# Second attention in head pairs on two row groups of TensorE, maxima over two PSUM banks in one VectorE operation, masks of the local attention on VectorE

## The chip, the cores and the metric

The kernel runs on one core of a Trainium2 chip. The metric is the device time in microseconds of one execution. TensorE is PE below, VectorE DVE, ScalarE ACT, GpSimd POOL, SyncE SP.

## The reference

Four layers follow each other on x of shape (32, 512, 256), each as x + layer(layernorm(x)): a local attention block, a mixture of experts, a second attention with a linear position bias, and the same mixture again.

```python
def _L0_attn_a_ref(x, ...):            # 16 heads of 16, buckets of 64 queries
    ...
    kc = jnp.concatenate([kp, kb], axis=2)          # the bucket before and the own one
    scores = jnp.einsum('bnihd,bnjhd->bnhij', qb, kc) * scale
    mask = (j < BUCKET) | (j - BUCKET <= i)
    scores = jnp.where(mask, scores, -jnp.inf)
    attn = jax.nn.softmax(scores, axis=-1)
    ...                                             # projection, layernorm, gelu MLP

def _L0_attn_b_ref(x, Wq, bq, Wk, bk, Wv, bv, Wo, bo):
    ...
    scores = jnp.einsum('bqhd,bkhd->bhqk', Q, K) * scale        # 512 x 512, no mask
    scores = scores + _alibi_bias(S, H, x.dtype)[None]          # slope[h] * (k - q)
    attn = jax.nn.softmax(scores, axis=-1)
    out = jnp.einsum('bhqk,bkhd->bqhd', attn, V).reshape(B, S, D)
    return out @ Wo + bo

def _L0_ffn_ref(x, expert_embeddings, first_linear, second_linear):
    ...                                             # 8 experts, top 2, capacity 2048 rows each
    inter = jax.nn.relu(jnp.einsum('ech,eih->eci', tokens, first_linear))
    out = jnp.einsum('eci,ehi->ech', inter, second_linear)
```

## The kernel before

The program has four stages behind each other: `phase_local` (local attention), `phase_experts`, `phase_alibi` (second attention) and `phase_experts` again. The two attention stages are software pipelines over the 32 batch elements. A period i works on several of them at once: F (layernorm, transposes, q and k of element i + 2), S (the maxima of the scores of i + 1), A (scores, exponentials and products of i), O (normalisation, projection, output of i - 1) and C (routing of i - 2). The order is written out by hand for each engine, in units u: 32 in the second attention, 49 in the local one.

Softmax needs the maximum of each query's scores ahead of the transposed scores. So each score is computed twice. The maxima jobs (S) put queries on the partitions and keys on the columns, and DVE reduces a bank to one column of `nm` (line 1503 in the second attention, line 724 in the local one). `nm` is transposed on PE (job mT, lines 1598 to 1603 and 890 to 895), copied by ACT into `mT` and brought by a DMA of SP (lines 1320 to 1322, 486 to 488) into one more row of the stacked queries `QS`. The score matmul (A) then yields score minus maximum, with keys on the partitions, and ACT takes the exponential (line 1441, 635).

q and k are kept as a high and a low float32r part. `QS` and `KS` stack them along the partitions (`stack_half`, line 355, 12 DMAs for half of the heads), so that one matmul over the rows gives hi·hi + hi·lo + lo·hi. In the second attention a matmul runs over 102 or 103 rows: 48 for each head of a pair, those of the other head being zero in `QS`, and six or seven for the bias and the maximum.

Second attention on PE, in unit u (lines 1644 to 1678): two score matmuls of 512 columns into banks 0 and 1 (line 1654), each after ACT has freed its own bank; in odd units the eight matmul records of the products with V, in four column groups of the array (line 1581); the maxima jobs, 64 a period, two or three in most units (line 1667), on banks 2, 3 and 4 in turn; and at most one other job of the list `MISC` (line 1245), on banks 6 and 7 in turn. Bank 5 holds the products. A job waits until its bank's last job was drained: v, n and y by DVE, the transposes tT, nT, zT and mT by ACT, and qk by ACT (line 1462) and then DVE (line 1513).

Local attention: a maxima job (lines 851 to 862) writes the mask by a bf16 matmul with the identity (line 857, 384 columns) into a bank, adds two matmuls of 192 columns, one for each head (line 860), and DVE reduces both in one operation (line 724). There are 32 jobs a period: 16 in units 0 to 39, and two in each of units 40 to 47, between the MLP's matmuls (lines 937 and 870). Jobs use banks 2 and 3 in turn.

Experts: 32 chunks of 512 rows a stage. PE computes h (24 matmuls, line 1213), transposes the next chunk's rows, waits for all four drained parts of h (lines 1218 and 1219; ACT makes the high half, DVE the low one, line 1169) and does 48 matmuls with w2 (line 1226).

## Time and profile before

| What | us |
|---|---|
| three timed runs | 6672.74, 6685.22, 6697.23 |
| median | 6685.22 |
| profiled execution | 6668.44 |
| its span, first to last instruction | 6666.5 |
| PE busy / share of the span | 6141.6 / 92% |
| DVE | 3655.0 / 55% |
| ACT | 2777.8 / 42% |
| POOL | 1645.9 / 25% |

Busy time counts a matmul from its issue to its modelled end, with the pipeline behind it. Where matmuls follow closely they overlap, so the busy share says that PE has work, not at what rate; rates are read from the distance between starts. The mean granted clock of the span is 0.962 of 2.4 GHz.

### The profile page before, as it was taken

The page shows a single profiled execution, that of the slowest core. Times are in us where ns is not written, and L with a number is a line of the kernel's source. Part 1 is how long each engine was busy: PE and PEld are TensorE (multiplying, and loading weights), DVE is VectorE, ACT ScalarE, POOL GpSimd, SP SyncE. Part 2 cuts the span into 40 slices and gives each one's busy share as a digit, 9 for nine tenths or more (in the row PEclk, how much of TensorE's full clock was granted, in tenths as well). Part 3 has the DMA queues.
Part 4 walks back from the last instruction along what each step waited for, and adds up shares of the span by engine and source line. Part 5 has one row for each costly group of instructions (what it writes and reads, how often), then busy time and mean ns, then how long its engine had stood idle before and what let it go on. Part 6 is the DMA issues. An engine that isn't in the chain of part 4 may idle for free. (4 is left out here: it accounts for less than half of the span.)

```text
span 6666.5 us, 114056 instructions
## 1 busy us (share of the span) xinstructions
PE 6141.6 (92%) x35584; PEld 3964.3 (59%) x35584; DVE 3655.0 (55%) x9499; ACT 2777.8 (42%) x5345; POOL 1645.9 (25%) x1492
## 2 busy tenths in 40 slices
PE   4999999999999999987985999999999999999698
PEld 2666666666666666656873555555555555554587
DVE  3444444444444444433445677777777777775344
ACT  1333334333333333332331555555555555555233
POOL 1122222222222222122441122222222222221344
PEclk7999999999999999988997999999999999999799
DMA  8544455444445544403665455555555444442354
GB/s 202 112 100 97 97 107 109 98 100 96 93 86 95 96 92 87 77 20 95 141 124 92 92 102 98 100 101 99 100 100 93 85 83 83 86 84 45 76 97 86
DMA packets 480213, 638.12 MB, mean 96 GB/s; under 512 B 59693, under 2 KB 301763, under 8 KB 479654
## 3 DMA queue, kind: packets, MB, share of 16 engines
q1 hardware_dynamic: 418048, 562.49, 42.5%
q0 software_dynamic: 61632, 68.47, 5.9%
q8 instruction: 341, 5.59, 0.4%
q14 instruction: 192, 1.57, 0.1%
HBM read 342.27 MB, written 320.34 MB: 99 GB/s over the span
## 5 line engine op out<-in xcount | busy, mean ns | idle before, releaser
L1503 DVE TENSOR_REDUCE b_nm<-b_bank 128x1 f32<-128x512 f32 x2048 | 1296.4, 684 | 463.5 <-PE b_bank L1667 442.6
L1441 ACT ACTIVATE b_pr<-b_bank 128x512 f32<-128x512 f32 x2048 | 1109.4, 595 | 708.8 <-PE b_bank L1654 695.1
L724 DVE TENSOR_REDUCE l_nm<-l_bank 128x2 f32<-128x384 f32 x1024 | 542.6, 552 | 965.8 <-PE l_bank L860 911.2
L1654 PE MATMUL b_bank<-b_QS,b_KS 103*128 103x512 f32 x2048 | 852.5, 481 | 34.3 <-issue 21.3
L1667 PE MATMUL b_bank<-b_KS,b_QS 102*128 102x512 f32 x2048 | 770.3, 448 | 77.3 <-DVE b_nm L1503 51.3
L635 ACT ACTIVATE l_pr<-l_bank 128x384 f32<-128x384 f32 (+2 forms) x1280 | 531.2, 424 | 637.5 <-PE l_bank L833 627.9
L1667 PEld LDWEIGHTS b_bank<-b_KS,b_QS 102*128 102x128 f32 x2048 | 365.4, 193 | 661.3 <-issue 443.5
L1581 PE MATMUL b_bank<-b_pr,b_VP 128*32 128x512 f32 x4096 | 569.0, 629 | 0.2 <-ACT b_oT L1429 0.2
L1654 PEld LDWEIGHTS b_bank<-b_QS,b_KS 103*128 103x128 f32 x2048 | 374.8, 195 | 256.2 <-ACT b_pr L1441 140.3
L833 PE MATMUL l_bank<-l_QS,l_KS 97*128 97x384 f32 (+2 forms) x1280 | 522.4, 415 | 0.0
L937 PE MATMUL l_bank<-l_nT,l_w 128*128 128x512 f32 x1024 | 492.4, 604 | 18.1 <-issue 10.7
L623 ACT ACTIVATE l_parts<-l_bank,l_bf 128x512 f32<-128x512 f32 x256 | 175.9, 687 | 760.7 <-PE l_bank L937 760.6
L860 PE MATMUL l_bank<-l_KS,l_QS 96*128 96x192 f32 x2048 | 491.8, 336 | 0.5 <-issue 0.5
L870 PE MATMUL l_bank<-l_w,l_parts 128*128 128x256 f32 x2048 | 479.2, 380 | 0.0
L870 PEld LDWEIGHTS l_bank<-l_w,l_parts 128*128 128x128 f32 x2048 | 390.0, 190 | 148.9 <-issue 107.7
L831 PE MATMUL l_bank<-l_mask_k,l_identb 128*128 128x384 bf16 (+2 forms) x1280 | 388.7, 304 | 48.5 <-issue 17.7
L1226 PE MATMUL e__bank<-e_w2p,e_h 128*128 128x256 f32 x3072 | 383.1, 284 | 49.3 <-DVE e_h L1169 49.3
L1226 PEld LDWEIGHTS e__bank<-e_w2p,e_h 128*128 128x128 f32 x3072 | 371.8, 191 | 62.9 <-issue 62.9
L860 PEld LDWEIGHTS l_bank<-l_KS,l_QS 96*128 96x128 f32 x2048 | 380.7, 200 | 24.4 <-issue 2.6
L857 PE MATMUL l_bank<-l_mask_q,l_identb 128*128 128x384 bf16 x1024 | 348.4, 340 | 43.8 <-DMA l_KS<-d_k_parts 21.1
L1213 PE MATMUL e__bank<-e_xT,e_w1p 128*128 128x512 f32 x1536 | 364.7, 394 | 12.5 <-DVE e_xT L1158 12.5
L281 POOL DMA_INDIRECT d_queue<-b_z,b_idx x256 | 253.2, 989 | 443.8 <-DVE b_idx L245 361.1
(230 smaller groups left out, 8881.3 us busy)
## 6 DMA issues: line engine op xcount, KB each, us to landing
l_QS<-d_q_parts SPq DMA_DIRECT2D x384, 128.0 KB, 7.7
l_KS<-d_k_parts SPq DMA_DIRECT2D x384, 128.0 KB, 8.0
b_QS<-d_q_parts SPq DMA_DIRECT2D x384, 128.0 KB, 7.0
b_KS<-d_k_parts SPq DMA_DIRECT2D x384, 128.0 KB, 7.5
e_x<-d_queue SPq DMA_DIRECT2D x64, 520.0 KB, 4.1
d_q_parts<-l_parts SPq DMA_DIRECT2D x64, 512.0 KB, 2.7
d_k_parts<-l_parts SPq DMA_DIRECT2D x64, 512.0 KB, 2.7
d_q_parts<-b_parts SPq DMA_DIRECT2D x64, 512.0 KB, 2.7
```

Of the source, the lines that this page charges most:

```text
L635: A.activation(pr[0:nk, slot % 2, 2 * e:2 * e + 2, 0:nq], bank[e][0:nk, 0:2 * nq].rearrange("p (h q) -> p h q", h=2), ACT.Exp).then_inc(fr ...
L724: V.tensor_reduce(nm[:, t, 2 * hp:2 * hp + 2], bank[at][:, 0:2 * QW].rearrange("p (h k) -> p h k", h=2), AX.X, ALU.max, negate=True).then_ ...
L833: M.matmul(to, KS[p][0:STACK + 1, hp, kt * P:kt * P + nk], QS[p][0:STACK + 1, 2 * hp:2 * hp + 2, q0:q1], start=False, stop=True).then_inc( ...
L860: ins = M.matmul(bank[at][:, e * QW:(e + 1) * QW], QS[p][0:STACK, 2 * hp + e, t * P:(t + 1) * P], KS[p][0:STACK, hp, t * P:t * P + QW], st ...
L870: ins = M.matmul(bank[5 + q][:, t % 2 * C:(t % 2 + 1) * C], G[m % 4][:, t * P:(t + 1) * P], w2[:, m, :], start=m == 0 and t % 2 == 0, stop ...
L937: ins = M.matmul(to[:], w1[:, c, k * P:(k + 1) * P], nT[:, c, :], start=c == 0, stop=c == CT - 1)
L1226: ins = M.matmul(bank[k][:, t % 2 * C:(t % 2 + 1) * C], h[:, hp, m, t * P:(t + 1) * P], w2[at][:, wp, m, :], start=(m, hp, wp) == parts[0] ...
L1441: A.activation(pr[:, slot % 2, 2 * (u % 2) + s, :], bank[k][:], ACT.Exp).then_inc(free[k], 1)
L1503: V.tensor_reduce(nm[:, t, h:h + 1], bank[at][:], AX.X, ALU.max, negate=True).then_inc(free[at], 1)
L1581: ins = M.matmul(outputs[32 * s:32 * s + 32, :], VP[p][:, kt, HG * g + s, :], pr[:, slot % 2, s, :], start=kt == 0, stop=kt == TT - 1)
L1654: M.matmul(bank[k][:], KS[p][0:ROWS + 1, 2 * g + e, kt * P:(kt + 1) * P], QS[p][0:ROWS + 1, HG * g + 2 * e + s, :], start=True, stop=True) ...
L1667: M.matmul(bank[at][:], QS[1 - p][0:ROWS, h, t * P:(t + 1) * P], KS[1 - p][0:ROWS, h // 2, :], start=True, stop=True).then_inc(full[at], 1)
```

## The change

Second attention. A pair of heads is split over the rows: head 0 on partitions 0 to 52, head 1 on 64 to 116, each with its own 48 rows, four rows of bias and one for the maximum (`of_parity`, `stack_pairs`). `QS` shrinks from 16 heads to 8 pairs and needs no zeros. The two matmuls of a pair read different row halves and write different banks. The maxima of a pair go to two banks side by side (2 and 3, or 4 and 5), and one DVE reduction takes both: 32 jobs a period for 64. The scores wait for both banks 0 and 1 before the first of two matmuls. The products' bank becomes 6, and all other jobs use bank 7. Maxima stand ahead of the products in a unit.

Local attention. The mask matmul goes. DVE adds the mask and takes the maximum in `tensor_tensor_reduce`, once for each head; the sign is turned in ACT's copy of mT. Experts: the wait for h is split into its four parts.

```diff
+def stack_pairs(sp, QS, KS, half, bounce, sem):
+    by_head = {k: v.rearrange("s (f a e d) n -> s f e d a n", f=2, e=2, d=HD) for k, v in bounce.items()}
+    for blk, (q, k) in enumerate(((0, 0), (0, 1), (1, 0))):
+        for e in range(2):
+            to = P // 2 * e + HD * blk
+            for dst, name, part in ((QS, "q", q), (KS, "k", k)):
+                sp.dma_start(dst[to:to + HD, 4 * half:4 * half + 4, :].bitcast(F32), by_head[name][part, half, e]).then_inc(sem, 16)
...
-                    copy(n, ("mT", 0), mT[:, :], NH // 2)
+                    copy(n, ("mT", 0), mT[:, :], NH // 2, scale=-1.0)
...
-                    V.tensor_reduce(nm[:, t, 2 * hp:2 * hp + 2], bank[at][:, 0:2 * QW].rearrange("p (h k) -> p h k", h=2),
-                                    AX.X, ALU.max, negate=True).then_inc(free[at], 1)
+                    apart(dve, S["dve_passed"])
+                    for e in range(2):
+                        of_head = bank[at][:, e * QW:(e + 1) * QW]
+                        ins = V.tensor_tensor_reduce(of_head, of_head, mask_q[:], 1.0, -3e38, ALU.add, ALU.max,
+                                                     nm[:, t, 2 * hp + e:2 * hp + e + 1])
+                    ins.then_inc(free[at], 1)
...
-            M.matmul(bank[at][:, 0:2 * QW].rearrange("p (h k) -> p h k", h=2), identb[:],
-                     mask_q[:].unsqueeze(1).broadcast_to([P, 2, QW]), start=True, stop=False)
             for e in range(2):
                 ins = M.matmul(bank[at][:, e * QW:(e + 1) * QW], QS[p][0:STACK, 2 * hp + e, t * P:(t + 1) * P],
-                               KS[p][0:STACK, hp, t * P:t * P + QW], start=False, stop=e == 1)
+                               KS[p][0:STACK, hp, t * P:t * P + QW], start=True, stop=True)
...
-            for m in range(IT):
-                pe.wait_ge(free[J.bank(("h", m))], J.drained(n, ("h", m)))
             for t in range(TT):
...
                 for m, hp, wp in parts:
+                    if t == 0 and (hp, wp) == PASSES[0]:
+                        pe.wait_ge(free[J.bank(("h", m))], J.drained(n, ("h", m)))
...
-    JM = Turns([(job, 6 + n % 2) for n, (_, job, _) in enumerate(MISC)])
-    JS = Turns([(("s", n), 2 + n % 3) for n in range(2 * UNITS)])
+    JM = Turns([(job, 7) for _, job, _ in MISC])
+    JS = Turns([(("s", n), 2 + 2 * (n % 2)) for n in range(NPAIR * TT)])
...
-        sp.dma_start(QS[buf][ROWS:ROWS + 1, 8 * f:8 * f + 8, :].bitcast(F32), mT[f][:, :].bitcast(F32)).then_inc(m_in[f], 16)
+        for e in range(2):
+            at = FIRST[e] + ROWS
+            sp.dma_start(QS[buf][at:at + 1, 4 * f:4 * f + 4, :].bitcast(F32), mT[f][4 * e:4 * e + 4, :].bitcast(F32)).then_inc(m_in[f], 16)
...
-        V.memset(QS[1][:].bitcast(F32), 0.0)
-        V.memset(KS[1][:].bitcast(F32), 0.0)
...
-                    V.tensor_reduce(nm[:, t, h:h + 1], bank[at][:], AX.X, ALU.max, negate=True).then_inc(free[at], 1)
+                    V.tensor_reduce(nm[:, k % TT, to:to + 5:4], both[at][:], AX.X, ALU.max, negate=True).then_inc(free[at], 1)
...
                     for s in range(2):
+                        pe.wait_ge(free[JA.bank(("st", 2 * u + s))], JA.turn(i, ("st", 2 * u + s)))
+                        apart(pe, S["pe_passed"])
+                    for s in range(2):
                         k = JA.bank(("st", 2 * u + s))
-                        pe.wait_ge(free[k], JA.turn(i, ("st", 2 * u + s)))
-                        M.matmul(bank[k][:], KS[p][0:ROWS + 1, 2 * g + e, kt * P:(kt + 1) * P],
-                                 QS[p][0:ROWS + 1, HG * g + 2 * e + s, :], start=True, stop=True).then_inc(full[k], 1)
+                        M.matmul(bank[k][:], of_parity(KS[p], s, ROWS + 1)[:, 2 * g + e, kt * P:(kt + 1) * P],
+                                 of_parity(QS[p], s, ROWS + 1)[:, 2 * g + e, :], start=True, stop=True).then_inc(full[k], 1)
+                for k in max_jobs(u) if "S" in on_now else ():
+                    hp, t = k // TT, k % TT
...
+                    for s in range(2):
+                        ins = M.matmul(both[at][:, s, :], of_parity(QS[1 - p], s, ROWS)[:, hp, t * P:(t + 1) * P],
+                                       of_parity(KS[1 - p], s, ROWS)[:, hp, :], start=True, stop=True)
+                    ins.then_inc(full[at], 1)
```

## Rows read from the trace of the kernel before

**Rows 1.** Busy time and granted clock, by stretches: local attention, then second attention.

```profile
core 0: us, PE busy (x) PEld busy (x) DVE busy (x) ACT busy (x) POOL busy (x), PEclk, DMA share, GB/s
60.00:2900.00 2840.00, 2714.64 (x17664) 1822.41 (x17664) 1322.51 (x3962) 1057.23 (x2135) 610.28 (x629) 0.98 0.50 100
3700.00:6100.00 2400.00, 2306.53 (x11403) 1245.55 (x11395) 1732.79 (x4057) 1282.68 (x2416) 517.46 (x496) 0.97 0.49 92
```

**Rows 2.** Timeline of TensorE, second attention: start us, us busy, engine, line, count.

```profile
4600.07 0.60 PE L1620 MATMUL b_bank<-b_ident,b_oT 128*128 128x128 f32 x4
4643.13 0.62 PE L1654 MATMUL b_bank<-b_QS,b_KS 103*128 103x512 f32 x2
...
4657.08 0.99 PE L1654 MATMUL b_bank<-b_QS,b_KS 103*128 103x512 f32 x2
4658.01 1.07 PE L1581 MATMUL b_bank<-b_pr,b_VP 128*32 128x512 f32 x8
4659.00 0.50 PE L1667 MATMUL b_bank<-b_KS,b_QS 102*128 102x512 f32 x1
...
4678.37 0.60 PE L1620 MATMUL b_bank<-b_ident,b_oT 128*128 128x128 f32 x4
```

**Rows 3.** Waits of TensorE's weight loads, second attention: us in total, times, longest.

```profile
PEld b_bank L1667 <- DVE b_nm L1503: 133.0, 261, 1.4
PEld b_bank L1654 <- ACT b_pr L1441: 108.1, 364, 0.7
```

**Rows 4.** Groups by line and shape, whole span: busy us, mean ns, idle before.

```profile
L1503 DVE TENSOR_REDUCE b_nm<-b_bank 128x1 f32<-128x512 f32 x2048 | 1296.4, 684 | 463.5 <-PE b_bank L1667 442.6 <-issue 12.7
L1441 ACT ACTIVATE b_pr<-b_bank 128x512 f32<-128x512 f32 x2048 | 1109.4, 595 | 708.8 <-PE b_bank L1654 695.1
...
L1462 ACT ACTIVATE b_parts<-b_bank,b_bqk 128x512 fp32r<-128x512 f32 x128 | 88.0, 688 | 307.7 <-PE b_bank L1616 307.7
L1513 DVE SCALAR_TENSOR_TENSOR b_parts<-b_bank,b_bqk,b_parts 128x512 fp32r<-128x512 f32 x128 | 96.3, 752 | 198.5 <-ACT b_parts L1462 198.5
...
L724 DVE TENSOR_REDUCE l_nm<-l_bank 128x2 f32<-128x384 f32 x1024 | 542.6, 552 | 965.8 <-PE l_bank L860 911.2 <-PE l_bank L901 26.4 <-issue 12.7
L761 DVE TENSOR_TENSOR l_rows<-l_bank,l_sums 128x256 f32<-128x256 f32 x128 | 54.3, 424 | 4.4
L1146 DVE TENSOR_TENSOR e_won<-e_x,e_slots 128x4 f32<-128x4 f32 x64 | 9.9, 155 | 0.0
```

**Rows 5.** Timeline of ScalarE and VectorE in the second attention.

```profile
4643.56 1.08 ACT L1441 ACTIVATE b_pr<-b_bank 128x512 f32<-128x512 f32 x2 [1.31 <-PE b_bank L1654]
4643.63 3.05 DVE L1503 TENSOR_REDUCE b_nm<-b_bank 128x1 f32<-128x512 f32 x5
...
4684.10 0.18 DVE L236 TENSOR_TENSOR b_prod<-b_o,b_rank 128x32 f32<-128x32 f32 x1
4685.90 0.25 DVE L1537 RECIPROCAL b_sums<-b_bank 128x16 f32<-128x16 f32 x1
```

**Rows 6.** Timeline of TensorE in the local attention.

```profile
1465.51 1.08 PE L901 MATMUL l_bank<-l_wqkv,l_hT 128*64 128x256 f32 x4
...
1520.93 0.33 PE L857 MATMUL l_bank<-l_mask_q,l_identb 128*128 128x384 bf16 x1
...
1521.30 0.34 PE L857 MATMUL l_bank<-l_mask_q,l_identb 128*128 128x384 bf16 x1
...
1556.16 1.08 PE L901 MATMUL l_bank<-l_wqkv,l_hT 128*64 128x256 f32 x4
```

**Rows 7.** Timeline of one chunk of the second expert stage.

```profile
6287.06 5.63 PE L1213 MATMUL e__bank<-e_xT,e_w1p 128*128 128x512 f32 x24
6292.53 1.03 PE L160 MATMUL e__bank<-e_ident,e_x 128*128 128x128 f32 x8
6293.35 0.69 DVE L1169 SCALAR_TENSOR_TENSOR e_h<-e__bank,e_h 128x512 fp32r<-128x512 f32 x1 [0.67 <-ACT e_h L1113]
6294.30 5.99 PE L1226 MATMUL e__bank<-e_w2p,e_h 128*128 128x256 f32 x48 [0.74 <-DVE e_h L1169]
```

More of the change, by code:

```diff
@@ L1250, in phase_alibi @@
     AT = {job: u for u, job, _ in MISC}
-    JM = Turns([(job, 6 + n % 2) for n, (_, job, _) in enumerate(MISC)])
-    JS = Turns([(("s", n), 2 + n % 3) for n in range(2 * UNITS)])
+    JM = Turns([(job, 7) for _, job, _ in MISC])
+    JS = Turns([(("s", n), 2 + 2 * (n % 2)) for n in range(NPAIR * TT)])
     JA = Turns([(("st", n), n % 2) for n in range(2 * UNITS)])
-    JO = Turns([(("o", g), 5) for g in range(NG)])
+    JO = Turns([(("o", g), 6) for g in range(NG)])
     def max_jobs(u):
-        first, last, jobs = 8, 3, NH * TT
+        first, last, jobs = 8, 3, NPAIR * TT
         rest = UNITS - first - last
@@ L1263, in before, with column, of_parity @@
             busy = min(v, first) + max(0, v - (UNITS - last))
-            return 3 * busy // 2 + (jobs - 3 * (first + last) // 2) * min(max(0, v - first), rest) // rest
-        done = (before(u), before(u + 1))
-        return range(*done)
+            return 3 * busy // 4 + (jobs - 3 * (first + last) // 4) * min(max(0, v - first), rest) // rest
+        return range(before(u), before(u + 1))
+    def column(hp, e):
+        return 8 * (hp // 4) + 4 * e + hp % 4
+    def of_parity(stack, e, rows):
+        return stack[FIRST[e]:FIRST[e] + rows]
     def sb(name, shape, dt=F32):
         return ctx.enter_context(nc.sbuf_tensor("b_" + name, shape, dt))
-    bank, full, free = banks(nc, ctx, used, "b")
-    outputs = bank[5]
+    both = {n: ctx.enter_context(nc.psum_tensor(f"b_bank{n}", [P, 2, 512], F32)) for n in (2, 4)}
+    bank = {n: ctx.enter_context(nc.psum_tensor(f"b_bank{n}", [P, 512], F32)) for n in (0, 1, 6, 7)}
+    full, free = ([semaphore(nc, used, f"b_{what}{n}") for n in range(8)] for what in ("full", "free"))
+    outputs = bank[6]
     ident = sb("ident", [P, P])
@@ L1288, in phase_alibi @@
     parts = [sb(f"parts{n}", [P, 2, T], F32R) for n in range(2)]
-    QS, KS = ([sb(f"{n}{p}", [P, heads, T], F32R) for p in range(2)] for n, heads in (("QS", NH), ("KS", NPAIR)))
+    QS, KS = ([sb(f"{n}{p}", [P, NPAIR, T], F32R) for p in range(2)] for n in ("QS", "KS"))
     VP = [sb(f"VP{p}", [P, TT, NH, 2 * HD]) for p in range(2)]
@@ L1388, in _ @@
         for p in range(2):
-            pool.dma_start(KS[p][STACK:ROWS + 1, :, :], a["c_alibi_k"]).then_inc(S["casts"], 16)
-            pool.dma_start(QS[p][STACK:ROWS, :, :], a["c_alibi_q"]).then_inc(S["casts"], 16)
+            for e in range(2):
+                k0 = FIRST[e] + BIAS
+                pool.dma_start(KS[p][k0:k0 + 5, :, :], a["c_alibi_k"][e]).then_inc(S["casts"], 16)
+                pool.dma_start(QS[p][k0:k0 + 4, :, :], a["c_alibi_q"][e]).then_inc(S["casts"], 16)
         chain_f = Chain(S["poolF_own"], pool, 1, S["pool_passed"])
@@ L1428, in copy_group @@
             act.wait_ge(S["pv_done"], TT * (NG * s + g + 1))
-            A.activation(oT[:, g, :], outputs[:], ACT.Copy).then_inc(free[5], 1)
+            A.activation(oT[:, g, :], outputs[:], ACT.Copy).then_inc(free[6], 1)
         def period(i, p, on_now):
@@ L1578, in products @@
             if kt == 0:
-                pe.wait_ge(free[5], JO.turn(i, ("o", g)))
+                pe.wait_ge(free[6], JO.turn(i, ("o", g)))
             for s in range(HG):
@@ L1598, in extra @@
             elif kind == "mT":
-                s, last = (i + 1, 31) if k == 0 else (i, 63)
+                s, last = (i + 1, 15) if k == 0 else (i, 31)
                 for q in (last - 1, last):
@@ L1660, in period @@
                         products(i - 1, 1 - p, NG * TT - 1)
-                for k in max_jobs(u) if "S" in on_now else ():
-                    at, h, t = JS.bank(("s", k)), k // TT, k % TT
-                    if k % 32 == 0:
-                        pe.wait_ge(stacked[k // 32], 16 * HALF_DMAS * (i + 2))
-                    pe.wait_ge(free[at], JS.turn(i + 1, ("s", k)))
-                    M.matmul(bank[at][:], QS[1 - p][0:ROWS, h, t * P:(t + 1) * P], KS[1 - p][0:ROWS, h // 2, :],
-                             start=True, stop=True).then_inc(full[at], 1)
                 if u in todo:
```

42 lines of the change are left out of this document (21 added, 21 removed).

## The prediction

> **What bounds the kernel now.** I read busy time and clock by stretches first [rows 1]. TensorE (PE) is busy 2714.64 of 2840 us in the local attention and 2306.53 of 2400 us in the second attention, at a granted clock of 0.98 and 0.97, which is the 2.4 GHz level almost throughout. VectorE (DVE) has 1322.51 and 1732.79 us there, ScalarE (ACT) 1282.68 us in the second. So PE's queue sets both stages, but in the second one its slack is thin: a period (one batch) is 4678.37 - 4600.07 = 78.3 us [rows 2], and the waits show already that DVE holds up the weight loads of the maxima for 133.0 us and ACT those of the scores for 108.1 us [rows 3]. With 2400 / 78.3 = 30.7 periods these are 4.3 and 3.5 us a period. A period of the local attention is 1556.16 - 1465.51 = 90.65 us [rows 6]. The two expert stages are PE's too, but with one wait in each chunk: PE ends its transposes, stands 0.74 us and is released by DVE's e_h [rows 7].
>
> The profiled execution took 6668.44 us for a span of 6666.5 us; the sum is made against that. The median of the three timed runs, 6685.22, is 0.25% above, which I add at the end.
>
> **Local attention: the mask goes from PE to DVE.** Per job a 384-column bf16 matmul goes. Jobs follow each other at 1521.30 - 1520.93 = 0.37 us [rows 6]. PE's rate is 24 matmuls of 512 columns in 6292.53 - 6287.06 = 5.47 us, 0.228 each [rows 7]; 384 columns are 0.17. What is left, two matmuls with a weight load each, takes 0.20: a load and 256 columns take 5.99 / 48 = 0.125 [rows 7], so 192 columns fit. 1024 jobs x 0.17 = 174 us of PE's path.
> The price is on DVE: one reduction of 384 columns, 0.552 us, becomes two operations of 192 columns with two sources, an output and a maximum. A two-source operation on 256 columns takes 0.424 us, and 512 columns 0.752 to 256's 0.424 gives 1.28 ns a column at most, 1.0 by the reductions (0.684 for 512, 0.552 for 384) [rows 4]: 0.36 us for 192 columns is the lower bound. No row has a maximum as a second result; if it costs one more of DVE's smallest operations, 0.155 us [rows 4], it is 0.52. I take 0.45, nearer to the two-source row, 0.9 a job. DVE has 1322.51 / 2840 x 90.65 = 42.2 us a period now; 32 x (0.9 - 0.55) = 11 us more still leaves 32 us free of some 85. PE waits a little longer where DVE's queue stands before it: I give back 10 us in all (0 to 50). Stage: -174 + 10 = **-164** (-174 to -124).
> The Trainium skill bears on the unseen part: its page "VectorE: DVE Perf Modes", section "Two Vector instructions with no wait between them", says that an operation which also writes out its accumulator is two instructions. By that rule the price would be the 0.52 end, 1.04 a job, with some 57 us of DVE in a period, and the stage would gain some 10 us less; no row of this trace shows it.
>
> **Experts.** The wait for all four halves of h is split, and each part of h is awaited where it is first read. PE is free of its transposes at about 6293.45, DVE's last e_h ends at 6293.35 + 0.69 = 6294.04, and the products start at 6294.30 [rows 7]. In the new order the fourth part is needed only after nine matmuls of 0.125, at 6294.6, so the stall goes whole, 0.8 us, and nothing is late next: DVE's two low parts of xT follow for 1.3 us and are needed 6 us on. 64 chunks x 0.8 = **-51** (-45 to -55).
>
> **Second attention, a period.** (1) Pairs. 64 score and 64 maxima matmuls of 512 columns at 0.228 are 29.2 us. Two heads now lie on different halves of the rows and may run together. Bounds for a pair: 0.228 (the second costs nothing) and 0.456 (no overlap). It still brings two weight loads; a load with its matmul fits into 0.125 [rows 7], so two need 0.25; I take 0.26: 64 x 0.26 = 16.6, **-12.6** (-14.6 to 0).
> (2) Changes of tiling. Today only the products (L1581) use another tiling, four column groups. Products issued at 4658.01 end at 4659.08; the next maxima matmul ends at 4659.50 [rows 2], 0.42 later where 0.228 would do: 0.19 for that change. These 32 changes stay. New are changes between row halves and the full array: 11 of the 22 other jobs (n, T, qk, y ...) stand in even units, with pairs on both sides (2 changes), 11 in odd units behind products (1 new change): 33. Bounds 0 and 0.19 each. I take 0.10, as these leave the columns whole: **+3.3** (0 to +6.3).
> The Trainium skill speaks against the change here: "TensorEngine Tiling (Array Packing)", section "Tiling Modes", says that changing the mode drains TensorE, while a change of tile inside a mode does not. By it all 33 would cost the 0.19 end, which is rival (B) below; the products' row agrees with the drain for column groups.
> (3) ACT's loop. Both scores of a unit now wait for both banks 0 and 1. From the scores' start to the first exponential is 0.43 us (4643.13 to 4643.56), two exponentials run 1.08 [rows 2, 5], handover and exposed loads are some 0.15: 1.7 us from unit to unit. In units 0, 22, 24, 28 and 30 PE has only its pairs, 0.6 us, so it waits 1.1 each; light even units add some 2.0: 7.5 us against 3.5 now, **+4.0** (+1.5 to +6).
> (4) One bank for all other jobs. Each job now waits for its predecessor, not for the one before that. After each of four qk: results leave through ACT (0.688) and then DVE (0.752) [rows 4], with pipeline and handovers 1.75 us, while PE's next unit is even and has 0.7 us of its own: 1.0 each, 4.0. mT 1 (unit 8) waits for n 2 (unit 7), and DVE puts the reduction (1.14), the router's operations (4684.10 to 4685.90, 1.8 us) and then n 2 in front [rows 5]: 2.7. cum, n 0 and n 1: 0.3 + 0.8 + 0.4. Together 8.2, of which 0.4 is there today: **+7.8** (+3 to +9). Behind a waiting job stand the scores of the next unit, so ACT starves with it.
> (5) DVE. One reduction over 1024 columns for two over 512. Five follow in 3.05 us, 0.61 each [rows 5]; 512 columns more at 1.02 ns make 1.14 for 1.22, and PE may be two pairs, 2.3 us, ahead instead of three banks, 1.8. Of the 4.3 us of waits I leave 2.0: **-2.3** (-4 to 0).
> Sum: -12.6 + 3.3 + 4.0 + 7.8 - 2.3 = +0.2 us a period, x 32 = **+6 us**. The saving is real and nearly all of it turns into waits. At the ends of the stage the last period, without maxima, goes at ACT's loop (+4), and the four memsets of QS and KS go (-4 of some 10, as the loads land about then).
> Edits at nothing: the maxima stand ahead of the products, which come 0.3 us later, but ACT needs their release only a unit on. The row of maxima is two DMAs for one, 64 more SP issues a stage, in gaps of 18 us and more between mT and its readers; stacking keeps 12 DMAs and its bytes; the -1 in ACT's copy of mT rides on a scale.
>
> **Total:** 6668.4 - 164 - 51 + 6 = 6459; with 0.25%, **6476 us**.
>
> **Rivals.** (A) As above, own range 6400 to 6560; chance 0.46. (B) Each change between row halves and the full array costs what the way out of the products costs: 33 x 0.19 = 6.3 for 3.3, +3.0 a period, x 32 = +96: 6572 us. For it: the only change in the trace costs that. Against: it regroups columns, these do not; and part would fall into waits that are there anyway. Chance 0.14. That is the rule of "TensorEngine Tiling (Array Packing)" in the Trainium skill, named above. (C) The row groups are cheap: pair 0.228, changes free, and the one bank costs only 4.9 since DVE is ahead: -14.6 + 0 + 6.0 + 4.9 - 1.8 = -5.5 a period, -176 in all instead of +6: 6294 us. For it: today's waits on other jobs are only 0.4. Against: the four qk drains are longer than PE's own work by any row. Chance 0.18. (D) The change doesn't do what it says: pairs run one after the other. 0 + 3.3 + 1.3 (ACT's loop) + 4.6 (one bank) - 3.1 (DVE) = +6.1, +195: 6665 us, at the edge of what the other stages save. No row shows row groups at all; that four column groups run together (L1581, eight records of 512 columns in 1.07 us [rows 2]) speaks against it. Chance 0.14. (E) Slower: DVE's new operation in the local attention is dear. DVE without its reductions has 42.2 - 17.7 = 24.5 us a period; 64 operations fill PE's 85 us from 0.95 us each, and the whole is slower than before from 1.05 us. At 1.15 the period is 98 us, +238: 6878 us. For it: this operation has no row. Against: every two-source row is under 0.8 at 512 columns. Chance 0.05; 0.03 for the rest.
> The range takes in A and B, most of C and the way to D: 6310 to 6640. About 0.3% is what a measurement of this kernel can tell from no change: faster than that 0.87 (A, B, C, half of D and of the rest), within it 0.08, slower 0.05.
>
> **What would show it.** Local attention: L857 gone, period near 85.5, DVE some 53 us of it. Experts: products no longer wait for e_h, chunk near 12.3. Second attention: period 78 +- 3; PE's busy time well down (pairs start within 0.1 of each other) while ACT's exponentials release the scores in even units, and jobs wait for DVE's parts and on. If the period is under 74, (4) or (2) was too dear (C); if the second of a pair ends 0.2 behind the first, (D); gaps of 0.2 at each change are (B). A stage that falls to the 1.2 GHz level for long would make all of it wrong.

## The result, and the profile after

The kernel became slower: 6767.91 us median (6763.83 to 6783.24) against 6685.72 (6672.74 to 6697.23), a ratio of 1.0128 with a 95% interval of 1.0103 to 1.0152. The forecast was 6476 us, faster with a chance of 0.87; the measured time is 292 us above it and outside its range. The profiled execution took 6770.85 us for a span of 6769.1 us; the granted clock is 0.919 over the span, against 0.962 before.

Busy time and clock by stretches of the changed kernel: local attention, then second attention, as in [rows 1] (span, then busy us of PE, PEld, DVE, ACT and POOL with their instructions, granted clock, DMA share, GB/s).

```profile
60.00:2820.00 2760.00, 2610.72 (x16572) 1733.09 (x16573) 1486.31 (x7026) 1054.19 (x2126) 607.38 (x628) 0.97 0.50 103
3600.00:6150.00 2550.00, 2079.84 (x11126) 898.23 (x11125) 1642.95 (x3029) 1266.78 (x2365) 504.88 (x485) 0.89 0.45 86
```

Against [rows 1] the second attention differs in two numbers that the sum had left as they were: PE is busy 82% of the time instead of 96%, and its granted clock is 0.89 instead of 0.97. The granted clock is a mean of two levels, 2.4 and 1.2 GHz, so 0.89 means 22% of the time at 1.2 GHz.

With the marks of both traces the 102.6 us by which the span grew come apart. The marks are the last matmul of L870 (L882 after), the issue of the first DMA that loads the weights of the second attention, and its first and its last scores.

| part | before | after | change | forecast |
|---|---|---|---|---|
| local attention, to its last job | 3017.5 | 2939.6 | -77.9 | -164 |
| experts: from there to the second attention, and from its last scores to the end | 485.7 + 509.8 | 454.1 + 480.2 | -61.3 | -51 |
| start of the second attention, 3503.17 to 3624.82 and 3393.66 to 3535.84 | 121.7 | 142.2 | +20.5 | 0 |
| its running periods, to 6156.65 and 6288.95 | 2531.8 | 2753.1 | +221.3 | +6 |

Twelve of the after kernel's periods, logits to logits, lie between 4032.20 and 5086.55, 87.9 us each; before it is 80.4 (13 of them, 4012.25 to 5057.05). Two of before, cut at the same job:

```profile
4416.05:4497.48 81.43, 77.16 (x383) 41.44 (x382) 58.11 (x137) 43.03 (x81) 17.73 (x17) 0.98 0.52 99
4497.48:4575.78 78.30, 75.24 (x384) 41.01 (x382) 58.10 (x137) 43.04 (x81) 17.72 (x17) 1.00 0.53 102
```

and three of after:

```profile
4119.88:4202.98 83.10, 69.27 (x387) 30.75 (x383) 56.30 (x105) 43.10 (x82) 17.65 (x17) 0.92 0.49 97
4202.98:4291.08 88.10, 70.12 (x386) 30.29 (x382) 56.59 (x105) 43.32 (x82) 17.71 (x17) 0.90 0.47 90
4466.46:4557.64 91.18, 75.97 (x387) 32.28 (x383) 56.52 (x105) 43.54 (x82) 17.70 (x17) 0.83 0.47 96
```

The work in each is the same, and the length goes with the clock: 83 us at 0.92, 91 us at 0.83. None of the changed kernel's twelve periods runs at 1.00; five of the 13 of before do. Inside a period the timeline of PE shows where the level changes:

```profile
4642.48 0.50 PE L1677 MATMUL b_bank<-b_QS,b_KS 53*128 53x512 f32 x2
4642.81 0.63 PE L1686 MATMUL b_bank<-b_KS,b_QS 52*128 52x512 f32 x4
4644.30 0.50 PE L1677 MATMUL b_bank<-b_QS,b_KS 53*128 53x512 f32 x2 [0.86 <-ACT b_pr L1464]
4644.73 1.06 PE L1602 MATMUL b_bank<-b_pr,b_VP 128*32 128x512 f32 x8
4645.73 2.61 PE L266 MATMUL b_bank<-b_wr,b_nT 128*128 128x8 f32 x16
4648.27 0.79 PE L1677 MATMUL b_bank<-b_QS,b_KS 53*128 53x512 f32 x2
4650.33 0.80 PE L1677 MATMUL b_bank<-b_QS,b_KS 53*128 53x512 f32 x2 [0.84 <-ACT b_pr L1464]
4651.48 1.93 PE L1602 MATMUL b_bank<-b_pr,b_VP 128*32 128x512 f32 x8
```

Pairs do run together: two maxima pairs (x4) take 0.63 us with their tail, and where one stands alone it takes 0.40, so a pair adds 0.23. In the units with few maxima PE waits 0.8 to 1.3 us for ACT's exponentials, then the logits are stretched, and from there products take 1.93 us instead of 1.06 and a pair 0.80 instead of 0.50. The waits of the matmuls that stand in the stage (us in total, times, longest; [rows 3] has those of the weight loads). In before the largest of this kind, with a releaser named, is the maxima's wait for DVE, 47.6 us in the same window, and the scores wait 6.5 us for ACT:

```profile
PE b_bank L1677 <- ACT b_pr L1464: 157.2, 222, 1.4
PE b_bank L1651 <- DVE b_parts L1534: 66.6, 58, 1.3
PE b_bank L1624 <- DVE b_on L1560: 64.1, 29, 2.6
PE b_bank L1686 <- DVE b_nm L1524: 34.4, 58, 0.9
PE b_bank L1624 <- DVE b_parts L1534: 33.5, 29, 1.2
PE b_bank L1641 <- DVE b_carry L231: 23.4, 28, 0.9
```

These are the waits of steps (3) and (4): the scores for both banks, y (L1651) behind the parts, mT 1 (L1624) 2.2 us behind on and mT 0 1.2 behind the parts, n 0 (L1641) 0.8 behind the router.

The local attention and an expert chunk of the changed kernel:

```profile
1519.05 0.33 PE L845 MATMUL l_bank<-l_mask_k,l_identb 128*128 128x384 bf16 x1
1519.08 0.48 PE L847 MATMUL l_bank<-l_QS,l_KS 97*128 97x384 f32 x1
1519.39 0.37 PE L872 MATMUL l_bank<-l_KS,l_QS 96*128 96x192 f32 x2
1519.59 1.91 PE L913 MATMUL l_bank<-l_wqkv,l_hT 128*128 128x256 f32 x8
...
1526.77 0.53 PE L861 MATMUL l_bank<-l_pr,l_VP 128*32 128x192 f32 x8
1527.23 0.47 PE L872 MATMUL l_bank<-l_KS,l_QS 96*128 96x192 f32 x2
1527.54 0.60 PE L927 MATMUL l_bank<-l_ident,l_oT 128*128 128x128 f32 x4
...
1590.31 0.78 PE L872 MATMUL l_bank<-l_KS,l_QS 96*128 96x192 f32 x4
1590.93 1.90 PE L949 MATMUL l_bank<-l_nT,l_w 128*128 128x512 f32 x4
...
3349.28 1.03 PE L160 MATMUL e__bank<-e_ident,e_x 128*128 128x128 f32 x8
3350.07 2.16 PE L1239 MATMUL e__bank<-e_w2p,e_h 128*128 128x256 f32 x16
```

The products follow the transposes in 0.79 us with no wait, where 1.77 passed in [rows 7]. A maxima job of the local attention takes 0.20 us where it follows the stage's own scores, but 0.31 behind the products and also between the MLP's matmuls (two jobs in 0.62), where [rows 6] has 0.37. And DVE's new operation, over the whole span:

```profile
L737 DVE CUSTOM_DVE_ANT_0 l_bank<-l_bank,l_mask_q 128x192 f32<-128x192 f32 x2048 | 680.4, 384 | 816.1 <-PE l_bank L872 745.1 <-issue 48.2 <-DVE l_lg L200 7.8
L737 DVE DVE_READ_ACCUMULATOR2_ANT l_nm<- 128x1 f32 x2048 | 287.3, 140 | 0.0
```

My theory from this (theory 1): the second attention's own terms are near the forecast, and what is missing in the sum is the clock, which falls since PE has both less to stream and more to wait for. Its rivals: the waits themselves are the cost and the clock follows (theory 2), or the changes of tiling are (theory 3).

### The profile page after: what moved, and what is told of

The parts are those of the page before. It is cut to its first block and busy times, and to the rows that moved or that the text cites. A ratio compares the mean times of both kernels' runs of the same rounds, so it can differ in the third digit from the quotient of the medians.

```text
span 6769.1 us, 116157 instructions
## 1 busy us (share of the span) xinstructions
PE 5834.6 (86%) x34560; PEld 3528.6 (52%) x34560; DVE 3756.2 (55%) x11545; ACT 2790.8 (41%) x5345; POOL 1637.1 (24%) x1494
## 5 line engine op out<-in xcount | busy, mean ns | idle before, releaser
L1524 DVE TENSOR_REDUCE b_nm<-b_bank 128x2 f32<-128x1024 f32 x1024 | 1228.7, 1220 | 448.3 <-PE b_bank L1686 433.7
L737 DVE CUSTOM_DVE_ANT_0 l_bank<-l_bank,l_mask_q 128x192 f32<-128x192 f32 x2048 | 680.4, 384 | 816.1 <-PE l_bank L872 745.1
L1677 PE MATMUL b_bank<-b_QS,b_KS 53*128 53x512 f32 x2048 | 570.3, 549 | 216.5 <-ACT b_pr L1464 186.4
L1602 PE MATMUL b_bank<-b_pr,b_VP 128*32 128x512 f32 x4096 | 642.9, 705 | 0.0
L1677 PEld LDWEIGHTS b_bank<-b_QS,b_KS 53*128 53x128 f32 x2048 | 220.8, 202 | 709.5 <-issue 705.6
L1686 PE MATMUL b_bank<-b_KS,b_QS 52*128 52x512 f32 x2048 | 456.2, 451 | 69.9 <-DVE b_nm L1524 43.2
L882 PE MATMUL l_bank<-l_w,l_parts 128*128 128x256 f32 x2048 | 479.5, 380 | 0.0
L882 PEld LDWEIGHTS l_bank<-l_w,l_parts 128*128 128x128 f32 x2048 | 389.9, 190 | 149.3 <-issue 107.7
L872 PE MATMUL l_bank<-l_KS,l_QS 96*128 96x192 f32 x2048 | 423.5, 309 | 48.6 <-DVE l_nm L737 26.1
L872 PEld LDWEIGHTS l_bank<-l_KS,l_QS 96*128 96x128 f32 x2048 | 322.6, 196 | 149.1 <-issue 81.7
L1225 PEld LDWEIGHTS e__bank<-e_xT,e_w1p 128*128 128x128 f32 x1536 | 287.1, 190 | 70.3 <-issue 12.9
L281 POOL DMA_INDIRECT d_queue<-l_z,l_idx x256 | 252.8, 987 | 236.8 <-DVE l_idx L245 152.9
```

What stands on the lines that cost most here:

```text
L281: pool.indirect_dma_start(d["queue"], bass.IndirectOffsetOnAxis(ap=b["idx"][:, n:n + 1], axis=0), z[:, n % TT, :], None, bounds_check=NE * ...
L737: ins = V.tensor_tensor_reduce(of_head, of_head, mask_q[:], 1.0, -3e38, ALU.add, ALU.max, nm[:, t, 2 * hp + e:2 * hp + e + 1])
L872: ins = M.matmul(bank[at][:, e * QW:(e + 1) * QW], QS[p][0:STACK, 2 * hp + e, t * P:(t + 1) * P], KS[p][0:STACK, hp, t * P:t * P + QW], st ...
L882: ins = M.matmul(bank[5 + q][:, t % 2 * C:(t % 2 + 1) * C], G[m % 4][:, t * P:(t + 1) * P], w2[:, m, :], start=m == 0 and t % 2 == 0, stop ...
L1225: ins = M.matmul(bank[k][:], w1[at][:, wp, c, m * P:(m + 1) * P], xT[:, xp, c, :], start=(c, wp, xp) == parts[0], stop=(c, wp, xp) == part ...
L1524: V.tensor_reduce(nm[:, k % TT, to:to + 5:4], both[at][:], AX.X, ALU.max, negate=True).then_inc(free[at], 1)
```

## The experiments

**The second attention alone, and the rest alone.** The first is before with every edit outside the second attention left out, the second has only those.

> The kernel before with only the second attention changed (row groups, both banks, one bank for other jobs); local attention and experts as before. After's trace puts the local attention's gain at 78 us and the experts' at about 60, so the rest of the +82 must be here: 6685 + 220 = 6905 us, by any theory of the cause. The prediction on record had +6. If it comes out under 6800, what the stages hand to each other matters (power, clock), not the second attention by itself. Granted clock in the stage as in after, 0.89.

> The kernel before with the change's local attention (mask on DVE) and experts (split wait), its second attention as before. After's trace puts the two at 78 and about 60 us, and the run of the second attention alone cost 222 of a difference of 82, which leaves 140: 6675 - 140 = 6535 us (6520 to 6550), the fastest of all versions. The prediction on record had -164 - 51 = -215 for it: 6460.

Measured: 6896.29 us, ratio 1.0333 (1.0316 to 1.035), clock 0.90 in the stage; and 6538.5 us, ratio 0.9783 (0.9766 to 0.9799). The parts add up (+222 and -140 give +82), so these runs show nothing that one stage hands to another, and the second version beats both kernels: it is the one to keep.

**The two halves of the second attention's change.** Row groups alone keep two banks for the other jobs and three single ones for the maxima:

```diff
-    JM = Turns([(job, 7) for _, job, _ in MISC])
-    JS = Turns([(("s", n), 2 + 2 * (n % 2)) for n in range(NPAIR * TT)])
+    JM = Turns([(job, 6 + n % 2) for n, (_, job, _) in enumerate(MISC)])
+    JS = Turns([(("s", n), 2 + n % 3) for n in range(2 * UNITS)])
...
+                    for s in range(2):
+                        pe.wait_ge(free[JS.bank(("s", 2 * k + s))], JS.turn(i + 1, ("s", 2 * k + s)))
```

> The kernel before with row groups alone: heads of a pair on different row halves, scores and maxima as pairs, but two banks for other jobs, three single banks for maxima, one reduction per head, products ahead of the maxima as before. By the prediction's terms -12.6 + 3.3 + 4.0 = -5.3 us a period, x 32: 6685 - 170 = 6515 us; with 0.19 for each change of tiling -2.3 a period: 6611. Theory 1 (the clock: with fewer columns to stream and waits between, PE is granted 1.2 GHz for parts of each period): granted clock 0.92 or lower in the stage and 6640 to 6720, no real gain. Theory 2 (the one bank for other jobs is what costs): clock above 0.95 and 6515 to 6611.

Banks alone are the same stage on 102 rows:

```diff
-                        ins = M.matmul(both[at][:, s, :], of_parity(QS[1 - p], s, ROWS)[:, hp, t * P:(t + 1) * P],
-                                       of_parity(KS[1 - p], s, ROWS)[:, hp, :], start=True, stop=True)
+                        ins = M.matmul(both[at][:, s, :], QS[1 - p][0:ROWS, 2 * hp + s, t * P:(t + 1) * P],
+                                       KS[1 - p][0:ROWS, hp, :], start=True, stop=True)
```

> The kernel before with everything of the second attention's change except the row groups: one bank for other jobs, maxima in two double banks with one reduction over both, scores waiting for both banks, maxima ahead of the products; but heads on 102 rows and matmuls one after the other. By the prediction's terms +4.0 + 7.8 - 2.3 = +9.5 us a period, x 32: 6685 + 304 = 6990 us (less where PE's longer pairs cover ACT's loop: 6900). Theory 1 (clock): PE is busier than in after, so the clock stays at 0.95 or higher and only the terms count, 6850 to 6990. Theory 2 (one bank costs more than was priced): over 6990 with long waits on DVE's n and on and ACT's parts at a full clock. Either way it is slower than before by more than 150.

And before with one bank for the other jobs and nothing else (`JM = Turns([(job, 7) for _, job, _ in MISC])`):

> The kernel before with one bank instead of two for the other jobs of the second attention and nothing else. The prediction priced this at +7.8 us a period (+3 to +9): 6675 + 250 = 6925 us at the ends +96 and +290. Theory 1 (clock): PE still streams every matmul by itself, so its clock stays at 0.95 or higher although it waits more, and the time is that of the waits alone, 6850 to 6930. Rival: waits of 1 to 2.5 us by themselves pull the clock down to 0.90 as in the changed kernel; then it is over 6950.

Measured: row groups alone 7128.36 us, ratio 1.0661 (1.062 to 1.0702); banks alone 6934.24, 1.0394 (1.0376 to 1.0411); one bank alone 6892.18, 1.032 (1.0303 to 1.0337). The two without row groups almost keep their clock (0.95 and 0.96 in this stretch, before 0.97) and cost about what the terms said: +214 us for (4), forecast at +250; +260 for (3), (4) and (5) together, forecast at +304. Row groups alone are the slowest kernel of all: both theories' expectations missed, and the forecast's own terms had 6515. The same stretch of 2000 us, first of that kernel, then of one bank alone:

```profile
3900.00:5900.00 2000.00, 1714.59 (x8070) 729.78 (x8066) 1249.20 (x2893) 918.42 (x1714) 371.00 (x357) 0.81 0.43 82
```

```profile
3900.00:5900.00 2000.00, 1787.52 (x8726) 948.97 (x8724) 1339.82 (x3119) 989.35 (x1852) 403.58 (x388) 0.96 0.46 87
```

The clock is 0.81: for almost two fifths of the time PE runs at 1.2 GHz. Of its matmuls' waits the largest (from 4000 to 6000 us) is its own kind, a pair needs two of three single banks free at once:

```profile
PE b_bank L1690 <- DVE b_nm L1520: 160.8, 194, 1.7
```

That is 160.8 / 2000 x 93.1 = 7.5 us a period of 93.1 (2979.9 / 32), where the changed kernel waits 34.4 us in 2550 for its wide banks. So one wide bank for a pair is worth more than it seemed.

**Idle work in PE's waits.** The test of the clock: more work, nothing else. The weights are a tile of zeros, the result is added onto the outputs' bank.

```diff
+        FILL = {0: 3, 8: 8, 12: 2, 16: 4, 20: 4, 22: 3, 24: 3, 28: 3, 30: 3}
...
+                for _ in range(FILL.get(u, 0) if {"A", "S", "F", "O", "C"} <= set(on_now) else 0):
+                    M.matmul(outputs[:].rearrange("p (a n) -> p a n", a=TT), nought[:],
+                             w["tri"][:].unsqueeze(1).broadcast_to([P, TT, P]), start=False, stop=False)
```

> The changed kernel with idle work put into PE's waits in the second attention: 34 bf16 matmuls of 512 columns a period with weights of zero, added onto the outputs' bank (so they add nothing), 3 in each of the units 0, 22, 24, 28 and 30, and 8, 2, 4, 4 ahead of the waits of mT 1, nT 0, y 0 and mT 0 (33 with 0.23 us each, 7.6 us of PE's time a period, and some changes of tiling). Theory 1 (the clock): more work on PE keeps its clock at 2.4 GHz, granted clock over 0.95 in the stage, and the kernel gets faster by doing more, 6560 to 6700 us against 6768. Theory 2 (the waits and tiling changes themselves are the cost, the clock follows and costs nothing): no gain, 6770 to 6850, as the idle work fills waits at best and lengthens the path at worst.

> The changed kernel with a third of the idle work: 1 matmul instead of 2 to 4 in each place, 3 instead of 8 ahead of mT 1; 11 a period instead of 34, but the same number of tiling changes. Theory 1 (clock): between the changed kernel without and with the full filling, granted clock about 0.92 in the stage, 6700 to 6750 us. If the filling worked through its places (another order or pace of the waits) rather than its amount, this would be at the 6656 us of the full one.

> The changed kernel with each pair of maxima matmuls run twice into the same two banks before DVE is told: 32 x 0.23 = 7.4 us more of PE work a period, no tiling changes more. Theory 1 (the clock falls since PE streams less): granted clock in the second attention back at 0.95 or higher and the time no more than now, 6650 to 6780 us. Theory 2 (clock is a symptom): the work lies on PE's path behind DVE's and ACT's waits and costs half to all of its own, 6768 + 120 to 240 = 6890 to 7000 us.

> The kernel with row groups alone (7128 us, granted clock 0.81 in the second attention) with the same idle work as in the run that filled the changed kernel: 34 matmuls of 512 columns with weights of zero a period. Theory 1 (clock): its clock comes back to 0.92 or more and the time falls to 6750 to 6950 us; a period at the 2.4 GHz level then shows what waiting for two of three single banks costs by itself. Theory 2 (DVE's release of three single banks is the cost, the clock a symptom): 7128 or more, since the idle work stands ahead of the same waits.

Measured: 6656.34 us for the changed kernel with its idle matmuls (33 a period, one fewer than the expectation counts) (ratio 0.9967, 0.9951 to 0.9984, faster than before and 112 us below the changed kernel); 6701.35 with 11, at a clock of 0.93 in the stage; 6809.65 with each maxima pair run twice; 6992.57 for the row groups alone with the same 33, 136 us less than without and at 0.93 for 0.81, but 43 us above the range expected. Periods of the filled kernel:

```profile
4364.46:4451.52 87.06, 75.76 (x420) 32.03 (x416) 56.99 (x105) 43.18 (x82) 17.69 (x17) 0.94 0.46 90
4451.52:4532.03 80.51, 71.84 (x419) 30.90 (x416) 56.36 (x105) 43.19 (x82) 17.67 (x17) 1.00 0.51 101
```

This is the reading on which the rest hangs. A kernel that does 7.6 us more of PE's work in each period takes 3.7 us less for it ((2753.1 - 2636.3) / 32), because its clock is 0.96 in the stage instead of 0.89. With a third of the work it is in between, though the places and tiling changes are the same, so amount counts and not place. Theory 2 had 6770 to 6850 for the filled kernel and is refuted as the whole of the cause. What stays in the filled kernel are dips around the turn of the loop, once in two periods: behind a wait of 2.25 us before 4540.80 that no other engine ends, products at 4544.83 take 1.94 us for 1.06. And its periods from first to last scores are still 2636.3 us where before has 2531.8, 104.5 more at nearly the same clock (0.96 and 0.97): that is what the waits and changes of tiling cost, at most, by themselves.

The doubled pairs miss both expectations: the clock rose only to 0.93, and the time went up by 42 us, neither down nor by 120 or more. Of 32 x 7.4 = 237 us of added work 195 cost nothing. How much of that the clock gave back and how much fell into waits that were there anyway (the scores' wait for ACT went from 157.2 to 125.8 us) this run doesn't tell.

The row groups alone keep a cost at a high clock too. No period of the filled version runs at 1.00; its shortest, at 0.98, take 85.0 to 85.3 us, where those of the filled changed kernel at 0.98 take 80.7 to 83.9 with the same idle work. So their three single banks are a cost of their own beside the clock.

**Is it the work alone?** From before, a part of the computation left out: the maxima are taken over the upper 256 columns and zero, DVE's operations are as long as they were.

```diff
-                    M.matmul(bank[at][:], QS[1 - p][0:ROWS, h, t * P:(t + 1) * P], KS[1 - p][0:ROWS, h // 2, :],
+                    M.matmul(bank[at][:, T // 2:T], QS[1 - p][0:ROWS, h, t * P:(t + 1) * P], KS[1 - p][0:ROWS, h // 2, T // 2:T],
```

> The kernel before with less work for PE and no other change in the second attention: each maxima matmul computes only the upper 256 of its 512 columns (the maxima are taken over these and zero, a part of the computation left out), while DVE's reductions still read 512. No tiling changes, no bank moves. 64 x 0.11 = 7.2 us of PE's stream a period go, x 32 = 230 us: as much as the pairs were to save. If the clock didn't matter: 6450 to 6560 us (all of it, or what DVE's and ACT's pace leaves). Theory 1 (the clock falls when PE streams less between its waits): granted clock in the stage at 0.93 or lower instead of 0.97 and 6600 to 6700 us, little or no gain for less work.

> The two runs that each left the clock at 0.96 put together: the kernel before with the maxima matmuls on 256 of 512 columns (a part of the computation left out: maxima over the upper half and zero) and with one bank for the other jobs. No row groups, no tiling changes. Theory 1, as it stands now (the clock falls where less streamed work and longer waits come together): granted clock in the second attention 0.93 or lower and 6820 to 6890 us, the saved work bringing nothing any more beside the 6892 of one bank alone. Rival (it is something of the row groups themselves, half the rows in use or the tiling changes, that lowers the clock): clock 0.95 to 0.96 and 6892 less some 50 to 80: 6810 to 6840, or less.

Measured: 6602.42 us (0.9882, 0.9863 to 0.9901) at a clock of 0.96 in the stage, and with one bank as well 6843.09 (1.0253, 1.0232 to 1.0274) at 0.94. The first is a miss of the theory as I had it: less work alone did not pull the clock down. Of 230 us of work 80 came back as time; DVE's release of the maxima banks took up part of the rest (37.3 us in before, in the same 2000 us):

```profile
PE b_bank L1669 <- DVE b_nm L1505: 68.3, 134, 1.4
```

The second lies between the two expectations in its clock: 0.94, above the 0.93 of theory 1 and below the 0.95 of the rival; its time is in the range of theory 1, but only 3 us above that of the rival, so the time doesn't decide. The clock over the whole execution does: 0.945 to 0.947 in its four executions, against 0.957 to 0.959 with less work alone, 0.956 to 0.959 with one bank alone, and 0.953 to 0.966 in the executions of before. So less work and longer waits together do lower it, where each alone stays in the scatter of before, without any row group, but less far than in the changed kernel, whose PE has still less to do (busy 1628.36 us of the same 2000 against 1712.78):

```profile
3900.00:5900.00 2000.00, 1712.78 (x8870) 937.92 (x8869) 1355.26 (x3171) 1005.95 (x1884) 416.11 (x399) 0.94 0.47 88
```

Whether matmuls on row halves count for less than others towards the clock stays open.

**The price of a change of tiling.** Before, with a small matmul behind the scores in 20 units a period, on 64 rows, and the same on 128 rows:

```diff
+                if u % 8 in (4, 5, 6, 7, 0) and {"A", "S", "F", "O", "C"} <= set(on_now):
+                    M.matmul(outputs[:, 0:NE], nought[0:P // 2, :], w["tri"][0:P // 2, 0:NE], start=False, stop=False)
```

> The kernel before with one small matmul (8 columns, weights of zero, added onto the outputs' bank) behind the scores in 20 of 32 units a period, on 64 rows instead of 128. 12 stand in even units between matmuls on all rows (2 changes of tiling each), 8 in odd units ahead of the products (1 change more): 32 changes in about 29 periods. Taken as in (A), 0.10 each: +3.2 us a period, 6678 + 93 = 6771; as in (B), 0.19 each: +6.1, 6855, less what falls into PE's waits (some 1.5 a period): 6810 to 6855. If changes are free: as the next run, 6678 to 6700.

> The control for the run before it: the same 20 small matmuls of 8 columns a period in the same places, but on all 128 rows, so that no tiling changes. The trace of before has small matmuls 0.03 us apart and short gaps between their loads: 20 x 0.03 to 0.1 = 0.6 to 2 us a period, 6678 + 17 to 58 = 6695 to 6736 by either theory.

Measured: 6701.72 us (1.0026, 1.001 to 1.0042) and 6679.91 (1.0002, 0.9987 to 1.0017); periods at full clock are 79.2 and 78.5. First the kernel with 64 rows, then that with 128:

```profile
4584.71 0.18 PE L1659 MATMUL b_bank<-b_tri,b_nought 64*128 64x8 bf16 x1
4584.81 0.73 PE L1671 MATMUL b_bank<-b_KS,b_QS 102*128 102x512 f32 x2
...
4592.04 0.60 PE L160 MATMUL b_bank<-b_ident,b_z 128*128 128x128 f32 x4
4592.40 0.72 PE L1656 MATMUL b_bank<-b_QS,b_KS 103*128 103x512 f32 x2
```

```profile
4504.51 0.18 PE L1659 MATMUL b_bank<-b_tri,b_nought 128*128 128x8 bf16 x1
4504.55 0.71 PE L1671 MATMUL b_bank<-b_KS,b_QS 102*128 102x512 f32 x2
```

The next matmul comes 0.10 us behind the small one on 64 rows and 0.04 behind that on 128, and a period grew by 0.7 us for its 32 changes, so this way a change costs 0.02 us on average and 0.06 in the place shown, less than in either (A) or (B). In the changed kernel itself the price is another:

```profile
4641.89 0.66 PE L160 MATMUL b_bank<-b_ident,b_z 128*128 128x128 f32 x4
4642.48 0.50 PE L1677 MATMUL b_bank<-b_QS,b_KS 53*128 53x512 f32 x2
```

Four transposes ahead of a pair take 0.59 us to the pair's start, where 0.36 passed ahead of scores on the full array (4592.04 to 4592.40 above): 0.23. Into the other jobs it is less; in the filled kernel a pair takes 0.37 to the transposes behind it instead of 0.23 to another pair, 0.14:

```profile
4444.52 0.43 PE L1690 MATMUL b_bank<-b_KS,b_QS 52*128 52x512 f32 x2
4444.89 0.66 PE L160 MATMUL b_bank<-b_ident,b_z 128*128 128x128 f32 x4
```

What makes the way back into pairs dearer than the small matmul did (the pairs' weight loads, or the length of what has to end first) these runs don't tell apart.

**The local attention's mask.** Before without PE's mask matmul of the maxima and with DVE's reduction as it was; the maxima are unmasked, a part of the computation left out.

```diff
-            M.matmul(bank[at][:, 0:2 * QW].rearrange("p (h k) -> p h k", h=2), identb[:],
-                     mask_q[:].unsqueeze(1).broadcast_to([P, 2, QW]), start=True, stop=False)
```

> The kernel before with PE's mask matmul of the maxima in the local attention left out and DVE's reduction as it was, so the maxima are taken over unmasked scores: it takes away only PE's part. The prediction had 0.17 us for each of 1024, -174: 6501 us. Theory by after's trace: a maxima job behind the products or another maxima job takes 0.31 instead of 0.37-0.38 (two f32 weight loads of 0.18 to 0.2 each are no longer hidden by the mask's stream), and only behind a scores' job 0.20: about 0.1 each, 6570 us. The difference to the whole local change is what DVE's dearer operations cost PE in waits: near nothing if this is 6570 to 6600 and the local attention's own gain 78.

Measured: 6605.52 us, ratio 0.988 (0.9862 to 0.9898): -73 us for PE's part alone, less than even the theory from the trace of after had (6570 us), and the whole local change gained 78 by the marks. So DVE's dearer operation costs PE nothing that these runs can tell, and the saving was mis-sized on PE.

**The start of the stage.** The changed kernel with `pool.wait_ge(S["weights"], LOADED)` ahead of POOL's eight loads.

> The changed kernel with the eight loads of the position rows held back until the weights are in. It tests one small part of the cost, the 20 us that the start of the second attention took longer (first weight DMA to first scores 142 us against 122): in the changed kernel POOL issues these loads beside the weights' (its memsets are gone) and the weights land at 27 us instead of within 15. If the loads collide with the weights: start back to 125 to 132 us and 6768 - 13 = 6755 us (6745 to 6765). If the start is long for the cold clock and the issue waits of PE: no change, 6768.

Measured: 6752.57 us (1.0111, 1.0084 to 1.0138), 15 us less. The two kernels' single runs overlap (6739.76 to 6767.73 here, 6763.83 to 6783.24 for the changed kernel), so the traces have to show it. First the changed kernel, then this one; the weights' first DMA goes out at 3393.66 and 3382.89.

```profile
3396.40 0.62 POOL L1412 DMA_DIRECT2D b_KS<-in_c_alibi_k  x1 [0.88 <-DVE b_ones L1503]
...
3420.44 0.17 DVE L1508 COPY b_z<-b_ids 128x4 f32<-128x4 f32 x1 [24.02 <-DMA b_wr<-in_router]
```

```profile
3393.03 0.17 DVE L1509 COPY b_z<-b_ids 128x4 f32<-128x4 f32 x1 [7.37 <-DMA b_wr<-in_router]
3393.62 0.62 POOL L1413 DMA_DIRECT2D b_KS<-in_c_alibi_k  x1 [8.88 <-DMA b_wr<-in_router]
```

The weights are there after 10.1 us instead of 26.8, and the first scores after 127.5 instead of 142.2. In before POOL issued its first such load at 3518.72, 15.5 us behind the first weights' DMA and not 2.7. The memsets that went had held POOL's loads back.

## Why the prediction was wrong, point by point

**The clock.** The failing step is the sum itself, "Sum: -12.6 + 3.3 + 4.0 + 7.8 - 2.3 = +0.2 us a period, x 32 = **+6 us**": it adds durations that all hold for 2.4 GHz. The forecast's last sign of being wrong named the danger ("A stage that falls to the 1.2 GHz level for long would make all of it wrong"), but it stood there without a price and without a chance. The clock it had put at nothing. The periods grew from 80.4 to 87.9 us on average, 7.5. At the 2.4 GHz level before has 78.3 and the filled kernel 80.5, its idle work included: +2.2 is the most that all other terms can make there. The changed kernel has no period at that level; so at least 7.5 - 2.2 = 5.3 us of a period are the clock's, of which 3.7 were had back with idle work in practice. (The 2.1 by which the mean period of before is above 78.3 are not all the clock's: once in two periods PE stands some 2 us at the turn of the loop, 1.94 ahead of 4423.27. The changed kernel has the same waits, 19.5 us in the stage for 21.3.)

**(1) Pairs**, 0.26 us each: in the right size. 0.23 for one pair behind another of its kind and 0.33 from scores to maxima (4642.48 to 4642.81) make 32 x 0.23 + 32 x 0.33 = 17.9 us for 29.2, -11.3 instead of -12.6. (D) is refuted.

**(2) Changes of tiling**, 33 x 0.10: too cheap. With 0.14 in and 0.23 out, 11 jobs in even units cost 0.37 and 11 in odd ones 0.23: 6.6 us a period, the size of rival (B), 3.3 more than taken. The rule of the Trainium skill, "TensorEngine Tiling (Array Packing)", section "Tiling Modes", that changing the mode drains TensorE, agrees with these rows; the small matmuls, at 0.02 to 0.06 a change, show that the price differs widely with what stands around the change.

**(3), (4), (5) ACT's loop, one bank, DVE**, +9.5 together: confirmed in kind, each wait where it was named, and a little dear. Banks alone have 2788.2 - 2531.8 = 256 us from first to last scores, 8.0 a period; (4) alone 2741.3 - 2531.8 = 209, 6.5 for 7.8. Both hold what little the clock lost there, 0.96 for 0.97 over these periods.

The terms so sized make -11.3 + 6.6 + 8.0 = +3.3 a period, a little over the +2.2 of the rows at full clock and 2 to 3 us above the forecast. By themselves, 32 x 2.2 to 3.3 = 70 to 106 us with -78, -61 and +20 elsewhere, they would have left the change level or a little faster (-49 to -13), not slower by 82. (C) is refuted: one bank was not hidden. Against the forecast of 6459 us for the profiled execution the miss of 312 us is then 86 in the local attention, -10 in the experts, 21 at the start of the second attention and 215 in its periods, of which 64 to 100 are the terms' sizes and the rest, 115 or more, the clock. No rival of the forecast had that mechanism.

**Edges at nothing**: +20 us. "the loads land about then" looked at the memsets' own time and not at what they held back: without them POOL's loads run beside the weights'.

**Local attention**, -164: -78. The step that failed is "What is left, two matmuls with a weight load each, takes 0.20". That came from 48 matmuls of 256 columns in one stream, 0.125 each though a load takes 0.19, so there the loads overlap with the matmuls around them. Here a job takes 0.31 behind the products and 0.62 / 2 = 0.31 between the MLP's matmuls, which have the tiling of the full array; it takes 0.20 only behind the scores. With the mask matmul ahead it was 0.37 in all. So the saving was 0.06 in most places and 0.17 in a few, 78 / 1024 = 0.076 on average. That the mask matmul had hidden the job's loads fits these rows; no run shows it by itself. The price on DVE was in range: 384 + 140 ns is the 0.52 end, where 0.45 was taken. The Trainium skill's rule from "VectorE: DVE Perf Modes", section "Two Vector instructions with no wait between them", shows in the trace as two instructions for each operation (384 and 140 ns). DVE's price cost the stage no time, and (E) never came near.

**Experts**, -51: -61, with the wait for e_h down to 0.7 us in all.

## What to carry to other kernels

A faster form of a matmul is worth its time only while the engine stays busy: before counting a saving on TensorE, look at the granted clock of the periods that are already light, and give the lower level a price and a chance of its own. Take a bank from other jobs only with the next wait named, and count what a removed instruction may have hidden (weight loads behind it, a load queue behind a memset) together with its duration. Make the independent parts of a change separately: here two of three were worth 140 us and the third cost 222.

## What the hardware showed that I had not expected

The waits ahead of a fall of the clock can be short: in the changed kernel's stretch shown above it falls during the logits (4645.73), behind waits of 1.03, 0.45 and 0.86 us that end at 4636.72, 4640.23 and 4644.30, with products right after the last, and products then run at 1.93 us for 1.06. Work whose result is zero makes the changed kernel 112 us faster (it stays 118 us slower than the version with the second attention as before). Less work alone (0.96) and longer waits alone (0.96) left the clock within the scatter of before (0.97), both together gave 0.94, and with row groups 0.90 (the second attention's change alone) and 0.81 (row groups on three single banks).
